# Storing a projection with longer runs, and loading filter rows in two transfers

### What does this kernel compute?

```python
x = x + conv_attention(_gn(x), ...)      # layer 0, x is (32, 192, 64, 64) float32
x = x + long_conv(_gn(x), ...)           # layer 1, 55x55 generated filter per channel

def conv_attention(x, ...):
    qk = conv2d(x, w_qk, b_qk, pad=0)                    # 1x1: 192 -> 384
    q, k = jnp.split(qk, 2, axis=1)
    v = conv2d(x, w_v, b_v, pad=0)                       # 1x1: 192 -> 192
    cape = conv2d(v, w_cape, b_cape, pad=2, groups=DIM)  # 5x5 depthwise
    q = im2cswin(conv2d(q, w_q5, b_q5, pad=2, groups=DIM) + cape)
    k = im2cswin(conv2d(k, w_k5, b_k5, pad=2, groups=DIM) + cape)
    ...                                                  # windowed softmax attention with v, 4 heads
    return windows2img(out, H_SP, W_SP, H, W) + cape
```

### What does the change do?

In the projection the order of the 32 products becomes channel half, image half. A tile now holds both halves of the image for one half of the channels, and q, k and v are laid out so that two groups of eight channels and both halves are adjacent: a store writes runs of 2,048 bytes where it wrote 512. Products 11 to 13 and 28 to 30 of an image are copied by VectorE, the others by ScalarE, and each PSUM slot has a semaphore of its own. ScalarE's splits move to other places between the copies. In the depthwise phase a load of eight channels now reads 1,024-byte runs (32 per partition) where it read 32 KB runs; its stores are as before. Each filter tile is loaded by two transfers of 64 partitions where it was one of 128. Attention loads v in two transfers per half.

```diff
+    uses = lambda k, s: sum(slot(j) == s for j in range(k))
+    EACH = [uses(4 * PAIRS, s) for s in range(SLOTS)]
+    BY_DVE = (11, 12, 13, 28, 29, 30)
...
-        tok = [[sb(f"a_tok{h}{c}", [P, NC, WH]) for c in range(2)] for h in range(2)]
+        tok = [sb(f"a_tok{c}", [P, NC // (2 * C8), 2, 2, C8 * WH]) for c in range(2)]
...
+        def place(k):
+            c, h, n = k // (2 * PAIRS), k // PAIRS % 2, k % PAIRS
+            return view(tok[c][:, :, :, :, :].rearrange("p g e h n -> p (g e h n)"), h * C8 * WH + 2 * n,
+                        [[1, 2], [2 * C8 * WH, NC // C8], [WH, C8]])
+
+        def product(k):
+            return ps[:, slot(k), :, 0:NC].rearrange("p b (g c) -> p b g c", c=C8)
...
-                for h in range(2):
-                    for c in range(2):
-                        u = 2 * h + c
-                        sp.wait_ge(prod_free, i * 32 + (PAIRS * (u + 1) + SLOTS))
+                for c in range(2):
+
+                    for s in range(SLOTS):
+                        sp.wait_ge(prod_free[s], i * EACH[s] + (uses(2 * PAIRS * (c + 1), s) + 1))
...
-                        out = [(0, 0, CHANNELS), (1, 0, NC - CHANNELS)] if c == 0 else \
-                            [(1, NC - CHANNELS, CHANNELS), (2, 0, CHANNELS)]
-                        o = 0
-                        for s, c0, c1 in out:
-                            dst = qkv[s][c0 // C8:c1 // C8, :, bass.ds(i, 1), h, :].rearrange("g p o n -> p (g o) n")
-                            piece = tok[h][c][:, o:o + c1 - c0, :].rearrange("p (g c) w -> p g (c w)", c=C8)
-                            sp.dma_start(dst, piece).then_inc(stored[u], 16)
-                            o += c1 - c0
+                    out = [(0, 0, CHANNELS), (1, 0, NC - CHANNELS)] if c == 0 else \
+                        [(1, NC - CHANNELS, CHANNELS), (2, 0, CHANNELS)]
+                    o = 0
+                    for s, c0, c1 in out:
+                        g0, g1 = c0 // (2 * C8), c1 // (2 * C8)
+                        dst = qkv[s][g0:g1, :, bass.ds(i, 1), :, :, :].rearrange("g p o e h n -> p (g o) (e h n)")
+                        piece = tok[c][:, o:o + g1 - g0, :, :, :].rearrange("p g e h n -> p g (e h n)")
+                        sp.dma_start(dst, piece).then_inc(stored[c], 16)
+                        o += g1 - g0
...
+            def take(i, k):
+
+                dve.wait_ge(prod, i * 32 + (k + 33))
+                dve.wait_ge(stored[k // (2 * PAIRS)], i * 32 + 32)
+                dve.tensor_copy(place(k), product(k)).then_inc(prod_free[slot(k)], 1)
...
+                if not first:
+                    for k in BY_DVE[:3]:
+                        take(i - 1, k)
...
+            def late(i):
+                for k in BY_DVE[3:]:
+                    take(i, k)
+
+            statistics(0, 0, 0, True)
             split(0, 0, 0)
             with dve.Fori(0, IMAGES // 2 - 1) as m:
                 i = m * 2
                 split(i, 0, 1)
                 statistics(m, 1, i + 1)
                 split(i + 1, 1, 0)
+                late(i)
                 split(i + 1, 1, 1)
                 statistics(m + 1, 0, i + 2)
                 split(i + 2, 0, 0)
+                late(i + 1)
...
-                act.wait_ge(prod, i * 32 + 16 * (h + 1))
+                act.wait_ge(prod, i * 32 + (3 + h) * PAIRS)
...
-
-                u, n = k // PAIRS, k % PAIRS
-                if n == 0:
-                    act.wait_ge(stored[u], i * 32 + 32)
+                c = k // (2 * PAIRS)
+                if k % (2 * PAIRS) == 0:
+                    act.wait_ge(stored[c], i * 32 + 32)
                 act.wait_ge(prod, i * 32 + (k + 33))
-                dst = view(tok[u // 2][u % 2][:, :, :].rearrange("p a b -> p (a b)"), 2 * n, [[1, 2], [WH, NC]])
-                act.activation(dst, ps[:, slot(k), :, 0:NC], ACT.Copy).then_inc(prod_free, 1)
+                act.activation(place(k), product(k), ACT.Copy).then_inc(prod_free[slot(k)], 1)
...
                 for k in range(4 * PAIRS):
-                    take(i, k)
+                    if k not in BY_DVE:
+                        take(i, k)
+                    if k == 0:
+                        split_rest(i, par, 1)
                     if k == 1:
-                        split_rest(i, par, 1)
-                    if k == 3:
                         split_first(i, par, 1)
                     if not last and k == 2 * PAIRS + 2:
                         root(i + 1)
-                    if not last and k == 2 * PAIRS + 6:
+                    if not last and k == 3 * PAIRS - 1:
                         split_rest(i + 1, 1 - par, 0)
                     if not last and k == 3 * PAIRS:
                         split_first(i + 1, 1 - par, 0)
...
-                for h in range(2):
-                    pe.wait_ge(lo, i * 4 + 2 * (h + 1))
-                    pe.wait_ge(copied, i * 2 + (h + 1))
-                    for c in range(2):
+                for c in range(2):
+                    for h in range(2):
+                        if c == 0:
+                            pe.wait_ge(lo, i * 4 + 2 * (h + 1))
+                            pe.wait_ge(copied, i * 2 + (h + 1))
                         for n in range(PAIRS):
-                            k = (2 * h + c) * PAIRS + n
+                            k = (2 * c + h) * PAIRS + n
                             if not last and k == 2 * PAIRS - 2:
...
-            def load(n, g):
-                sp.dma_start(raw[n][:, :], rows(scratch_in[n], g)).then_inc(landed[n], 16)
+            def load(n, g, e):
+
+                src = scratch_in[n][bass.ds(g, 1), :, :, e, :, :].rearrange("o p b h n -> (o p) b (h n)")
+                sp.dma_start(raw[n][:, :].rearrange("p (b n) -> p b n", b=IMAGES), src).then_inc(landed[n], 16)
...
                 row = a["w5"][bass.ds(n, 1), :]
-                src = bass.AP(tensor=row.tensor, offset=row.offset, ap=[[1, PW], [U5, HEIGHT], [1, HEIGHT * U5]])
-                pool.dma_start(t5[r][:, :], src).then_inc(t_landed[r], 16)
+
+                for u in range(PW):
+                    src = bass.AP(tensor=row.tensor, offset=row.offset + u, ap=[[U5, HEIGHT], [1, HEIGHT * U5]])
+                    pool.dma_start(t5[r][u * HEIGHT:(u + 1) * HEIGHT, :], src).then_inc(t_landed[r], 16)
...
-                    sp.dma_start(tile(rv[h][:, :]), rows(qkv[2], i, h)).then_inc(v_landed[h], 16)
+                    for e in range(2):
+                        src = qkv[2][:, :, bass.ds(i, 1), e, h, :].rearrange("g p o n -> p (g o) n")
+                        sp.dma_start(pairs(rv[h])[:, :, e, :], src).then_inc(v_landed[h], 16)
...
-    qkv = [scratch(n, [CG, P, IMAGES, 2, C8 * WH]) for n in ("q", "k", "v")]
+    qkv = [scratch(n, [CG // 2, P, IMAGES, 2, 2, C8 * WH]) for n in ("q", "k", "v")]
```

More of the change, by code:

```diff
@@ L258, in project_phase @@
         sums = lambda o: ps_sums[:, o:o + 1]
-        w_src = tok[1][1][:, 0:3 * QKV // WH, :].rearrange("p a b -> p (a b)")
+        w_src = tok[1][:, :, :, :, :].rearrange("p g e h n -> p (g e h n)")
         src = [w_src[:, n * QKV:(n + 1) * QKV] for n in range(3)]
@@ L263, in project_phase @@
         x_landed = [sem(f"a_x_landed{i}") for i in range(2)]
-        stored = [sem(f"a_stored{i}") for i in range(4)]
-        steps, summed, rooted, normed, hi, copied, lo, prod, prod_free, bn, passed = (sem("a_" + n) for n in (
-            "steps", "summed", "rooted", "normed", "hi", "copied", "lo", "prod", "prod_free", "bn", "passed"))
+        stored = [sem(f"a_stored{i}") for i in range(2)]
+        steps, summed, rooted, normed, hi, copied, lo, prod, bn, passed = (sem("a_" + n) for n in (
+            "steps", "summed", "rooted", "normed", "hi", "copied", "lo", "prod", "bn", "passed"))
+        prod_free = [sem(f"a_prod_free{i}") for i in range(SLOTS)]
         block = ctx.enter_context(nc.Block())
+        def place(k):
[4 more added lines that the diff above has]
+            return ps[:, slot(k), :, 0:NC].rearrange("p b (g c) -> p b g c", c=C8)
         @block.sync
@@ L309, in _ @@
                 image(IMAGES - 2 + par, par, False)
-            for u in range(4):
-                sp.wait_ge(stored[u], 32 * (IMAGES + 1))
+            for c in range(2):
+                sp.wait_ge(stored[c], 32 * (IMAGES + 1))
         @block.gpsimd
         def _(pool):
-            for u in range(4):
-                pool.sem_inc(stored[u], 32)
+            for c in range(2):
+                pool.sem_inc(stored[c], 32)
             for h in range(2):
@@ L330, in _, with statistics @@
             dve.tensor_tensor(w_rest_lo[:, :], src[2][0:BIAS_HI + 1, :], w_rest_lo[:, :].bitcast(F32), ALU.subtract).then_inc(w_split, 1)
-            def statistics(m, par, i):
+            def take(i, k):
+                dve.wait_ge(prod, i * 32 + (k + 33))
+                dve.wait_ge(stored[k // (2 * PAIRS)], i * 32 + 32)
+                dve.tensor_copy(place(k), product(k)).then_inc(prod_free[slot(k)], 1)
+            def statistics(m, par, i, first=False):
```

(30 more changed lines are left out.)

### What does the profiler show before the change?

How to read it: one execution, slowest core, us unless ns; L and a number is a source line. 1 busy time by engine, 2 the same in 40 slices (tenths; PEclk the granted TensorE clock), 3 DMA queues, 4 the chain that set the end, 5 groups by cost and what they waited for, 6 DMA issues and landing times. The chain is left out here.

```text
span 14057.3 us, 230568 instructions
## 1 busy us (share of the span) xinstructions
PE 13382.5 (95%) x75776; PEld 11097.1 (79%) x75776; DVE 10912.7 (78%) x14129; ACT 8450.3 (60%) x11182; POOL 4846.6 (34%) x3804
## 2 busy tenths in 40 slices
PE   6988889999999899999999999969999999999999
PEld 5888866666666677777777777759999999999999
DVE  4444456666666588888888888879999999999999
ACT  5887843333333377777777777745555555555555
POOL 1111111111111166666666666633333333333332
PEclk9999999999999999999999999989999999999999
DMA  6999986776677655555555555534444444444443
GB/s 157 240 230 237 238 250 238 252 253 241 232 241 241 215 136 136 137 141 143 142 143 137 136 136 139 144 107 129 121 120 126 128 126 128 114 128 126 127 127 89
DMA packets 2103363, 2329.41 MB, mean 166 GB/s; under 512 B 212738, under 2 KB 1991746, under 8 KB 2044226
## 3 DMA queue, kind: packets, MB, share of 16 engines
q1 hardware_dynamic: 1860354, 1839.83, 44.8%
q0 software_dynamic: 242688, 486.86, 16.2%
HBM read 1507.09 MB, written 817.40 MB: 165 GB/s over the span
## 5 line engine op out<-in xcount | busy, mean ns | idle before, releaser
L77 PE MATMUL e_ps<-e_xh,e_th 128*128 128x480 f32 (+7 forms) x8640 | 2947.0, 341 | 68.6 <-DVE e_xl L1417 68.6
L79 PE MATMUL e_ps<-e_xh,e_tl 128*128 128x480 f32 (+7 forms) x8640 | 2955.5, 342 | 0.0
L78 PE MATMUL e_ps<-e_xl,e_th 128*128 128x480 f32 (+7 forms) x8640 | 2948.4, 341 | 0.0
L1064 DVE TENSOR_REDUCE c_nmax<-c_ps_s 128x2 f32<-128x512 f32 x2048 | 1407.7, 687 | 762.8 <-PE c_ps_s L919 710.0
L1024 ACT ACTIVATE c_prob<-c_ps_s,c_nmax 128x256 f32<-128x256 f32 x4096 | 1718.1, 472 | 407.1 <-DVE c_nmax L1064 379.7
L77 PEld LDWEIGHTS e_ps<-e_xh,e_th 128*128 128x128 f32 x8640 | 1621.8, 188 | 154.3 <-DVE e_xl L1417 70.1
L1355 POOL TENSOR_TENSOR e_g<-e_t 128x3777 f32<-128x3777 f32 x192 | 1245.3, 6486 | 1432.2 <-DVE e_xl L1417 1403.2
L78 PEld LDWEIGHTS e_ps<-e_xl,e_th 128*128 128x128 f32 x8640 | 1624.1, 188 | 86.9
L79 PEld LDWEIGHTS e_ps<-e_xh,e_tl 128*128 128x128 f32 x8640 | 1622.4, 188 | 80.6
L77 PE MATMUL b_ps<-b_xh,b_th 128*128 128x512 f32 x3456 | 1510.8, 437 | 177.1 <-DVE b_xl L652 177.1
L637 ACT ACTIVATE b_th<-b_t 128x384 fp32r<-128x384 f32 x576 | 519.8, 903 | 1908.2 <-PE b_ps L79 1478.4
(11 more groups left out here) (150 smaller groups left out, 27560.9 us busy)
## 6 DMA issues: line engine op xcount, KB each, us to landing
e_t<-kpad POOLq DMA_DIRECT2D x384, 944.8 KB, 10.5
b_t<-in_w POOLq DMA_DIRECT2D x576, 192.0 KB, 12.0
q<-a_tok SPq DMA_DIRECT2D x64, 1536.0 KB, 17.9
k<-a_tok SPq DMA_DIRECT2D x128, 768.0 KB, 12.4
v<-a_tok SPq DMA_DIRECT2D x64, 1536.0 KB, 15.4
b_raw_v<-v SPq DMA_DIRECT2D x24, 4096.0 KB, 27.3
b_raw_q<-q SPq DMA_DIRECT2D x24, 4096.0 KB, 15.6
b_raw_k<-k SPq DMA_DIRECT2D x24, 4096.0 KB, 28.3
```

Source lines behind the costliest of these rows:

```text
L77: pe.matmul(out, w_hi, x_hi, start=start, stop=False)
L78: pe.matmul(out, w_hi, x_lo, start=False, stop=False)
L79: return pe.matmul(out, w_lo, x_hi, start=False, stop=stop)
L1064: dve.tensor_reduce(nmax[:, h, :], ps_s[:, h % 2, :].rearrange("p (b t) -> p b t", b=2), AX.X, ALU.max, negate=True).then_inc(maxed, 1)
```

### How long did it take before?

| what | us |
|---|---|
| time, median of 3 runs (lowest to highest) | 14179.71 (14161.61 to 14189.93) |
| the profiled execution, its own time | 14058.98 |
| its span | 14057.3 |
| TensorE matmuls, busy | 13382.5 (95%) |
| VectorE, busy | 10912.7 (78%) |
| ScalarE, busy | 8450.3 (60%) |
| GpSimd, busy | 4846.6 (34%) |

### What was predicted before the run?

The prediction took stores on full DMA engines to bound the projection, and late Toeplitz loads to make TensorE wait in the depthwise phase. It summed 14,180 - 135 (projection) - 95 (depthwise) = 13,950 us, range 13,870 to 14,060.

### What happened to the run time?

Faster: a run takes 2.8% less time than it did.

The changed kernel took 13780.58 us (median of 4 runs, 13773.15 to 13787.56); beside it the kernel before took 14184.82 us. The ratio is 0.9717 with a 95% interval of 0.9701 to 0.9734: 404 us faster. The profiled execution was one of these four, 13782.02 us, with a span of 13780.3 us. Between the two profiled executions the difference is smaller, 14057.3 - 13780.3 = 277 us, since the one before was 103 to 135 us faster than the timed ones.

What follows compares the result with a forecast made beforehand.

Steps and rivals of the forecast that it cites:

- the base: Whole kernel: the time of the kernel before, 14,180 us, from which the predicted savings were subtracted.
- the depthwise term: Depthwise phase: filter-tile loads in a third as many packets cut TensorE's waits, saving an expected 95 us.
- the 230 of the forecast: Whole kernel: the predicted saving, 135 us in the projection and 95 us in the depthwise phase together.
- 136 us at most: Depthwise phase: upper limit of the saving, TensorE's 41.7 us of waiting in 177 steps scaled to 576 steps.
- The projection term: Projection: longer store runs end the waits for storing, saving 4.2 of 5.9 us per image, about 135 us.
- Copies on VectorE: Projection: six copies per image on VectorE cost about 5 us, leaving ScalarE 26 copies taking 31 us.
- The way to a slower kernel: Projection: TensorE waits for splits and VectorE's copies, 57 us per image, Toeplitz loads still late: 14,280 us; chance of slower 0.05.

### Why was the prediction wrong?

The direction was right; the time lay 90 us under the range of 13,870 to 14,060 us.

**Main cause of the measured gain.** The tiles of filter rows (Toeplitz tiles) no longer come late in the depthwise phase. On one chip, kernel before and changed kernel traced beside each other, that phase went from 2939 to 2757.5 us, 181.5 of 249 us; with the filter loads in two transfers and nothing else the kernel gained 182 us (14017.6 to 13835.7 us) and the phase took the same 2757 us. The projection gave 79 us more (1651 to 1572 us), and some 26 us went the other way outside these two phases. In the runs beside the result the gain was 404 us; the 155 us beyond 249 were not found in any trace.

**The steps that failed, in numbers.** The sum was "14,180 - 135 - 95", and the miss is 170 us. In the two traces that belong to the result, it comes apart like this, to within 2 us: 121 us are the base, since the traced execution of the kernel before took 14,059 us and not 14,180; 99 us are the depthwise term, 194 us there and not 95; and against that the projection gave 104 us and not 135, and 21 us were lost outside the two phases.

**The base, 14,180 us: the largest part, cause open.** Savings read from one traced execution were taken from the median of others that were 121 us slower, and that no trace showed. In later runs on two chips the kernel before took 14,018 us, and the changed kernel was 249 us faster on the chip where it ran too; in the runs of the result it took 14,185 us, while the changed kernel moved by 11 us only (13,770 to 13,781 us). The late tiles do vary, with the depthwise phase of the old loads between 2932 and 2968 us in four traces, so waits for transfers may explain the slow runs, but that is argued: no execution that slow was traced. That 249 us lies near the 230 of the forecast is luck: beside it one term was 56 us too large, the other some 87 too small, and 26 us went the other way.

**The depthwise term, 95 us and "136 us at most": the limit itself was wrong.** The wait was read rightly: tiles of filter rows came late, and both the split into two transfers and shorter packets beside them cure it. But the limit counted only TensorE's idle time and put nothing for its clock. The idle time did go, 126 us of it (133.0 to 7.1), and beyond that the matmuls left took 56 us less for the same work: the granted clock over the phase went from 0.97 to 1.00. With TensorE's 35 stops of 1.7 to 6.7 us had come 33 stretches of work at 1.2 GHz and not 2.4, 150 us in all; the changed kernel has none after its first steps. The Trainium skill ("TensorE: Matmul & The Clock Gate", "Part 1: The HAM clock gate") says that the clock has these two levels and follows how busy the engine was; the trace agrees. The forecast also read 550 bytes as the size of a packet of these loads. That was a mean: per tile of 192 KB 42 packets of 4,608 bytes and two of 1,536 carry the data, and 294 of 12 bytes go beside them. What made a tile late is that its data packets went only two at a time, each pair some 1.45 us after the last while 32 KB packets were in flight; in two transfers sixteen start together.

**The projection term, 135 us: too large, and for a wrong reason.** The forecast charged 47% of the DMA engines' time to runs of 512 bytes, and made storing cheap by runs of 2,048. With the new order and stores cut back to 512-byte runs the kernel took 13,773 us, as fast as the whole change, with the engines busy at 0.93 of the stretch from 300 to 1700 us and not 1.08. The share above 100% measured packets held up, not their size: at the median a packet of 512 bytes took 27 ns in either case, but on the mean 37.0 ns before and 28.7 ns with the new order. What held them up before, and which part of the new arrangement frees them, stays open. Storing was what held the projection, as forecast: ScalarE stood 128 us for stores in the kernel before and not at all after. With that gone TensorE still waits for the copies, 90 us in all or 2.8 us per image, where it waited 140 us or 4.4 before; the forecast had 5.9 us from a part of the phase and kept 4.2 of them. So 79 us came on that chip: 51 of idle time and 28 of faster matmuls, as the clock rose from 0.97 to 0.99.

**Copies on VectorE: counted as relief, worth nothing.** With all copies back on ScalarE the changed kernel took 13,762 us. Six copies given to VectorE in the kernel before left its projection at 1649 us (1651 without); that kernel took 14,058 us and not 14,018, but the loss stands mostly in the depthwise phase, where more filter tiles came late. On VectorE a copy took 1,153 ns at the median in the changed kernel; the forecast had 5 us for six, from a row with 746 ns for 512 columns.

**The way to a slower kernel** (TensorE waiting at each image for splits and for VectorE's copies) didn't come about: its longest waits for copies within the projection were 1.4 us.

### What carries over to other kernels?

When a small, needed transfer shares the DMA engines with a large one, look at how many of its packets go one after the other, and at the length of the packets beside it. Here a turn cost what the neighbour's packet cost (1.25 us for 32 KB), so spreading the data over more packets in flight or shortening the neighbour each cured it. The mean bytes per packet can mislead: here it hid hundreds of tiny packets that carried none of the data. A queue share near or above 100% does not say that runs are too short; compare the median and the mean time of a packet before lengthening them. Where TensorE stands, price the stop as the idle time and the half-clock stretch after it, and check that the traced execution is as slow as the times that the saving is taken from.

### What did the runs show of the hardware?

- With 32 KB packets in flight the DMA engines gave the other queue one packet for each of theirs (292 to 308 in 24 us). Loads of 192 KB whose data packets went in pairs some 1.45 us apart then took 39.6 us to land (median of five), where the median of all is 11.7 us.
- A source pattern with a two-element outer dimension of stride one element, over 64 rows of 1,536 bytes, became 42 packets of 4,608 bytes and two of 1,536, sent two at a time, with 294 packets of 12 bytes beside them; what the 12-byte packets are for isn't shown. The same data in two transfers became 32 packets of each of the two larger sizes, up to sixteen at once.
- Packets of 512 bytes ran at 254 GB/s from 300 to 1700 us of the projection, with 8 KB loads beside them, as fast as packets of 2,048 bytes (253 GB/s).
- TensorE's idle time of 133 us in the depthwise phase, most of it in 35 stops of 1.7 to 6.7 us, came with 33 stretches at 1.2 GHz and 56 us of slower matmuls.
- The kernel before took 14,018, 14,018 and 14,028 us on three chips and 14,185 us in the runs beside the result; the changed one stayed within 0.3%.
